# A segment sum over graph nodes: the node number split 391 by 8, with a bf16 one-hot as moving operand

**Profiler page.** One profiled execution on the slowest core, in us unless ns is written; L12 is line 12 of the kernel. 1 busy time (PEld: TensorE's weight loads), 2 busy tenths in 40 slices (PEclk: granted clock), 3 DMA queues, 4 the chain that ended last, 5 costly groups with the idle time before them and its releaser, 6 DMA issues. The chain is left out here.

```text
span 8090.9 us, 120571 instructions
## 1 busy us (share of the span) xinstructions
PE 5735.0 (71%) x33629; PEld 3894.9 (48%) x33630; DVE 5932.4 (73%) x11485; ACT 1608.0 (20%) x2672; POOL 4326.6 (53%) x4145
## 2 busy tenths in 40 slices
PE   3544443474444688886999998455488699999999
PEld 2433332364444455554555555244244466666555
DVE  5766665483333899998999998899400488888898
ACT  0011110011100455553222221143000122222000
POOL 0477776677776677774677777000000477777000
PEclk9999999555555899998999999699899555555899
DMA  2122222331112333334211111122444311112000
GB/s 101 47 62 63 64 64 47 106 77 37 36 37 36 72 84 84 84 82 57 49 44 43 44 44 37 39 110 84 169 181 170 127 32 31 32 32 30 0 0 1
DMA packets 486790, 514.23 MB, mean 64 GB/s; under 512 B 249566, under 2 KB 392806, under 8 KB 476107
## 3 DMA queue, kind: packets, MB, share of 16 engines
q1 hardware_dynamic: 343198, 446.64, 17.8%
q0 software_dynamic: 132160, 43.32, 6.0%
q10 hardware_dynamic: 11232, 21.73, 0.9%
HBM read 415.02 MB, written 96.22 MB: 63 GB/s over the span
## 5 line engine op out<-in xcount | busy, mean ns | idle before, releaser
L1298 POOL DMA_INDIRECT sh_ring<-node,sh_idx x832 | 859.0, 1032 | 1488.7 <-DVE sh_idx L1935 1229.7
L1547 POOL DMA_INDIRECT slots<-sm_rec,sm_row x832 | 898.6, 1080 | 388.7 <-issue 209.1
L1374 POOL DMA_INDIRECT mx_ring<-node,mx_idx x832 | 862.2, 1036 | 322.3 <-issue 248.1
L949 POOL DMA_INDIRECT mid_ring<-typed,mid_idx x832 | 872.9, 1049 | 258.5 <-issue 253.2
L438 POOL DMA_INDIRECT slots<-rank_staged,rank_row_i x800 | 827.8, 1035 | 284.9 <-issue 261.0
L416 PE MATMUL rank_found<-rank_next_sb,rank_hot_hi_t 25*125 25x128 f32 x1600 | 374.3, 422 | 616.2 <-ACT rank_next_sb L398 612.0
L1657 PE MATMUL sm_sums<-sm_both,sm_hot 128*128 128x512 f32 x1664 | 787.7, 596 | 0.4 <-DVE sm_both L1578 0.2
L1154 PE MATMUL mid_sums<-mid_ring,mid_hot_d 128*128 128x17 f32 x1664 | 391.8, 375 | 455.2 <-DMA mid_ring<-typed,mid_idx 442.8
L416 PEld LDWEIGHTS rank_found<-rank_next_sb,rank_hot_hi_t 25*125 25x125 f32 x1600 | 347.4, 324 | 641.9 <-issue 637.5
L1154 PEld LDWEIGHTS mid_sums<-mid_ring,mid_hot_d 128*128 128x128 f32 x1664 | 383.3, 313 | 471.9 <-issue 471.9
L2175 PE MATMUL srl_sums<-srl_outer,srl_hot_lo 128*128 128x400 f32 x1664 | 561.5, 501 | 7.4 <-DVE srl_outer L2157 7.4
(11 more groups left out here) (406 smaller groups left out, 12861.0 us busy)
## 6 DMA issues: line engine op xcount, KB each, us to landing
strips<-near SPq DMA_DIRECT2D x76, 1600.0 KB, 10.3
mx_far<-far_row SPq DMA_DIRECT2D x208, 256.0 KB
rank_key_row<-key_rows SPq DMA_DIRECT2D x100, 488.3 KB
near<-adj_whole SPq DMA_DIRECT2D x175, 256.0 KB, 2.0
sm_low<-low_row SPq DMA_DIRECT2D x208, 128.0 KB
sh_low<-low_row SPq DMA_DIRECT2D x104, 256.0 KB, 3.3
feat_t<-mid_out ACTq DMA_DIRECT2D x104, 204.0 KB
mx_feat<-feat_t SPq DMA_DIRECT2D x208, 102.0 KB
```

What stands on the lines that cost most here:

```text
L949: pool.indirect_dma_start(ring[:, n % DEEP, j, 0:D], None, m.typed, bass.IndirectOffsetOnAxis(ap=idx[:, t:t + 1], axis=0)).then_inc(gather ...
L1298: pool.indirect_dma_start(ring[:, h, j, :], None, table, bass.IndirectOffsetOnAxis(ap=idx[:, h, j:j + 1], axis=0)).then_inc(part, 16)
L1374: pool.indirect_dma_start(ring[:, n % DEEP, j, :], None, m.node40, bass.IndirectOffsetOnAxis(ap=idx[:, t:t + 1], axis=0)).then_inc(gathere ...
L1547: pool.indirect_dma_start(m.slots2, bass.IndirectOffsetOnAxis(ap=row2[:, t:t + 1], axis=0), rec2[:, t, :], None).then_inc(ordered, 16)
```

**Old kernel.**

| what | value |
|---|---|
| time, median of 3 runs | 8085.39 us (8075.77 to 8088.75) |
| span of the profiled execution | 8090.9 us |
| busy: TensorE matmul / weight load / VectorE | 5735.0 / 3894.9 / 5932.4 us |
| busy: ScalarE / GpSimd | 1608.0 / 4326.6 us |
| first and last matmul of the source stage start at | 7523.2 / 8084.2 us |
| granted TensorE clock, 7400 to 7518 us (stage ahead) | 0.50 |
| granted TensorE clock, 7530 to 8084 us (source stage) | 1.00 |

**Task.**

```python
def _L3_gnn_ref(x, edge_index, W1, b1, W2, b2):
    ...
    msg_s = coef[:, None] * jnp.einsum('eij,ej->ei', L_sd, xd)
    msg_d = coef[:, None] * jnp.einsum('eji,ej->ei', L_sd, xs)
    out = x - jnp.zeros_like(x).at[src].add(msg_s) - jnp.zeros_like(x).at[dst].add(msg_d)
    return jax.nn.relu(out)
...
h = jnp.maximum(_layernorm(x, axis=-1), 0.0)
x = x + _L3_gnn_ref(h, edge_index, L3_gnn_W1, L3_gnn_b1, L3_gnn_W2, L3_gnn_b2)
return x
```

**Modification.** The node number is split the other way: its high part has 391 values and its low part 8. In each turn VectorE makes eight bf16 one-hots of 392 columns, one instruction per tile, from an fp16 row of column numbers and a scalar per partition. It splits the messages into three bf16 parts and multiplies each part with the 8-wide one-hot of the low part, which is made for all tiles ahead of the loop, into `outer` (128 x 1024 bf16 per part, the tiles interleaved in pairs). TensorE runs three bf16 matmuls per tile, with 128 columns of `outer` (8 low values times 16 features, two bf16 apart) stationary and the 392-column one-hot moving, all into one PSUM bank. The sum then lies as (low value, feature) by high part, so it is transposed by TensorE in four pieces, and `h` and `x` go through DRAM during the loop to stand in the same layout. `finish` is folded into the stage.

```diff
-def to_sources(nc, m):
-
-    total = NT // TB
+def to_sources(nc, m, out):
+
+    total, HI = NT // TB, 392
+    FULL = 3 * P
     with ExitStack() as ctx:
         sb, ps, sem = makers(nc, ctx, "srl")
         src_i, hi_i, lo_i = (sb(n, [P, NT], I32) for n in ("src_i", "hi_i", "lo_i"))
-        hi, lo, real = sb("hi", [P, NT]), sb("lo", [P, NT]), sb("real", [P, NT])
-        hot_lo, hot_hi = sb("hot_lo", [P, 2, TB, P]), sb("hot_hi", [P, TB, NB])
-        outer = sb("outer", [P, 2, TB, NB * D])
-        sums = ps("sums", [P, 512])
-        step, hi_s, outer_s, used = sem("step"), sem("hi_s"), sem("outer_s"), sem("used")
-        block = ctx.enter_context(nc.Block())
+        hi, real = sb("hi", [P, NT]), sb("real", [P, NT])
+        lo = sb("lo", [P, NT], BF16)
+        eight, iota16 = sb("eight", [P, 8, 2], BF16), sb("iota16", [P, HI], FP16)
+        hot8 = sb("hot8", [P, NT // 2, 8, 2], BF16)
+        value = sb("value", [P, 2, TB])
+        hot = sb("hot", [P, 2, TB, HI], BF16)
+        part, rest = sb("part", [P, 3, TB // 2, D, 2], BF16), sb("rest", [P, TB // 2, D, 2])
+        outer = sb("outer", [P, 2, 3, TB // 2, 8, D, 2], BF16)
+        total_sb, h2, x2 = sb("total_sb", [P, HI]), sb("h2", [P, 4, P]), sb("x2", [P, 4, P])
+        sums, turned = ps("sums", [P, 512]), ps("turned", [P, 4, P])
+        names = ("step", "iota_s", "kept", "moved", "part_s", "outer_s", "used", "all_s", "turned_s", "added", "done", "saved")
+        step, iota_s, kept, moved, part_s, outer_s, used, all_s, turned_s, added, done, saved = map(sem, names)
+        block = ctx.enter_context(nc.Block())
+
+        @block.gpsimd
+        def _(pool):
+            pool.iota(iota16[:, :], pattern=[[1, HI]], base=0, channel_multiplier=0,
+                      allow_small_or_imprecise_dtypes=True).then_inc(iota_s, 1)
+            pool.iota(eight[:, :, :], pattern=[[1, 8], [0, 2]], base=0, channel_multiplier=0,
+                      allow_small_or_imprecise_dtypes=True).then_inc(iota_s, 1)
+
+        @block.sync
+        def _(sp):
+            with nc.allow_non_contiguous_dma(reason="sixteen features of a node"):
+                for k, t in enumerate((m.h, m.x)):
+                    sp.dma_start(m.flat2[k].rearrange("(b q d) -> q b d", q=P, d=D), t[:, :, :]).then_inc(kept, 16)
+            sp.wait_ge(kept, 32)
+            for k, t in enumerate((h2, x2)):
+                rows = m.flat2[k].rearrange("(r c) -> r c", c=P)
+                sp.dma_start(t[:, 0:3, :], rows[0:FULL, :].rearrange("(c q) k -> q c k", q=P)).then_inc(moved, 16)
+                sp.dma_start(t[0:8, 3, :], rows[FULL:FULL + 8, :]).then_inc(moved, 16)
+            sp.wait_ge(done, 2)
+            flat = out.rearrange("n d -> (n d)")
+            last = FULL + 6
+            sp.dma_start(flat[0:FULL * P].rearrange("(c q k) -> q c k", q=P, k=P), x2[:, 0:3, :]).then_inc(saved, 16)
+            sp.dma_start(flat[FULL * P:last * P].rearrange("(q k) -> q k", k=P), x2[0:6, 3, :]).then_inc(saved, 16)
+            sp.dma_start(flat[None, last * P:N * D], x2[6:7, 3, 0:N * D - last * P]).then_inc(saved, 16)
+            sp.wait_ge(saved, 48)
 
         @block.vector
         def _(dve):
             nc.vector.tensor_scalar(real[:, :], m.fields[:, :, LO], 0.0, None, ALU.is_ge)
             nc.vector.tensor_copy(src_i[:, :], m.fields[:, :, SRC]).then_inc(step, 1)
             dve.wait_ge(step, 1)
-            nc.vector.tensor_single_scalar(hi_i[:, :], src_i[:, :], 7, ALU.logical_shift_right).then_inc(step, 1)
-            nc.vector.tensor_single_scalar(lo_i[:, :], src_i[:, :], P - 1, ALU.bitwise_and).then_inc(step, 1)
+            nc.vector.tensor_single_scalar(hi_i[:, :], src_i[:, :], 3, ALU.logical_shift_right).then_inc(step, 1)
+            nc.vector.tensor_single_scalar(lo_i[:, :], src_i[:, :], 7, ALU.bitwise_and).then_inc(step, 1)
             dve.wait_ge(step, 3)
-            nc.vector.tensor_copy(lo[:, :], lo_i[:, :])
             nc.vector.scalar_tensor_tensor(hi[:, :], hi_i[:, :], 1.0, real[:, :], ALU.add, ALU.mult).then_inc(step, 1)
-            dve.wait_ge(step, 4)
+            nc.vector.tensor_copy(lo[:, :], lo_i[:, :]).then_inc(step, 1)
+            dve.wait_ge(iota_s, 2)
+            dve.wait_ge(step, 5)
+            nc.vector.tensor_scalar(hi[:, :], hi[:, :], -1.0, None, ALU.add).then_inc(step, 1)
+            wide = [P, NT // 2, 8, 2]
+            nc.vector.tensor_tensor(hot8[:, :, :, :], lo[:, :].rearrange("q (a t) -> q a t", t=2)[:, :, None, :].to_broadcast(wide),
+                                    eight[:, None, :, :].to_broadcast(wide), ALU.is_equal).then_inc(step, 1)
+            dve.wait_ge(step, 7)
 
             def turn(q, h):
                 n = 2 * q + h
                 now = bass.ds(n * TB, TB)
-                nc.vector.tensor_tensor(hot_hi[:, :, :], hi[:, now][:, :, None].to_broadcast([P, TB, NB]),
-                                        m.iota_row[:, None, 1:NB + 1].to_broadcast([P, TB, NB]), ALU.is_equal).then_inc(hi_s, 1)
+                x = m.parts[:, now, :].rearrange("q (a t) d -> q a d t", t=2)
+                nc.vector.tensor_copy(value[:, h, :], hi[:, now]).then_inc(step, 1)
+                nc.vector.tensor_copy(part[:, 0], x).then_inc(part_s, 1)
                 wait(dve, used, n - 1)
-                nc.vector.tensor_tensor(hot_lo[:, h], lo[:, now][:, :, None].to_broadcast([P, TB, P]),
-                                        m.iota_row[:, None, :].to_broadcast([P, TB, P]), ALU.is_equal)
-                dve.wait_ge(hi_s, n + 1)
-                nc.vector.tensor_tensor(outer[:, h].rearrange("q t (s d) -> q t s d", d=D),
-                                        m.parts[:, now, :][:, :, None, :].to_broadcast([P, TB, NB, D]),
-                                        hot_hi[:, :, :, None].to_broadcast([P, TB, NB, D]), ALU.mult).then_inc(outer_s, 1)
-                dve.wait_ge(outer_s, n + 1)
+                dve.wait_ge(step, n + 8)
+
+                def hots(first):
+                    for j in range(first, first + TB // 2):
+                        nc.vector.tensor_scalar(hot[:, h, j, :], iota16[:, :], value[:, h, j:j + 1], None, ALU.is_equal)
+
+                def outers(k):
+                    shape = [P, TB // 2, 8, D, 2]
+                    flags = hot8[:, bass.ds(n * (TB // 2), TB // 2), :, :][:, :, :, None, :].to_broadcast(shape)
+                    return nc.vector.tensor_tensor(outer[:, h, k], part[:, k, :, None, :, :].to_broadcast(shape), flags, ALU.mult)
+
+                hots(0)
+                dve.wait_ge(part_s, 4 * n + 1)
+                nc.vector.tensor_tensor(rest[:, :, :, :], x, part[:, 0], ALU.subtract).then_inc(part_s, 1)
+                hots(TB // 2)
+                dve.wait_ge(part_s, 4 * n + 2)
+                nc.vector.tensor_copy(part[:, 1], rest[:, :, :, :]).then_inc(part_s, 1)
+                outers(0)
+                dve.wait_ge(part_s, 4 * n + 3)
+                nc.vector.tensor_tensor(part[:, 2], rest[:, :, :, :], part[:, 1], ALU.subtract).then_inc(part_s, 1)
+                outers(1)
+                dve.wait_ge(part_s, 4 * n + 4)
+                outers(2).then_inc(outer_s, 1)
 
             batches(dve, total, 3, 1, turn)
             dve.wait_ge(used, total)
-            nc.vector.tensor_tensor(m.h[:, :, :], m.h[:, :, :], sums[:, 0:NB * D].rearrange("q (b d) -> q b d", d=D),
-                                    ALU.add).then_inc(step, 1)
+            nc.vector.tensor_copy(total_sb[:, :], sums[:, 0:HI]).then_inc(all_s, 1)
+            dve.wait_ge(turned_s, 1)
+            dve.wait_ge(moved, 64)
+            nc.vector.tensor_tensor(h2[:, 0:3, :], h2[:, 0:3, :], turned[:, 0:3, :], ALU.add).then_inc(added, 1)
+            nc.vector.tensor_tensor(h2[0:8, 3, :], h2[0:8, 3, :], turned[0:8, 3, :], ALU.add).then_inc(added, 1)
+            dve.wait_ge(added, 1)
+            nc.vector.scalar_tensor_tensor(x2[:, 0:3, :], h2[:, 0:3, :], 0.0, x2[:, 0:3, :], ALU.max, ALU.add).then_inc(done, 1)
+            dve.wait_ge(added, 2)
+            nc.vector.scalar_tensor_tensor(x2[0:8, 3, :], h2[0:8, 3, :], 0.0, x2[0:8, 3, :], ALU.max, ALU.add).then_inc(done, 1)
 
         @block.tensor
         def _(pe):
@@ -2172,31 +2235,16 @@
                 n = 2 * q + h
                 pe.wait_ge(outer_s, n + 1)
                 for j in range(TB):
-                    last = nc.tensor.matmul(sums[:, 0:NB * D], hot_lo[:, h, j, :], outer[:, h, j, :], start=False, stop=True,
-                                            skip_group_check=True)
+                    for k in range(3):
+                        last = nc.tensor.matmul(sums[:, 0:HI], outer[:, h, k, j // 2, :, :, j % 2].rearrange("q l d -> q (l d)"),
+                                                hot[:, h, j, :], start=False, stop=True, skip_group_check=True)
                 last.then_inc(used, 1)
 
             batches(pe, total, 1, 1, turn)
-
-
-def finish(nc, m, out):
-
-    with ExitStack() as ctx:
-        sb, ps, sem = makers(nc, ctx, "fin")
```

(22 more changed lines are left out.)

**Effect.** New time over old: 0.9885, so faster.

The changed kernel takes 7992.73 us (median of 4 runs, 7981.31 to 7999.74) against 8083.34 us for the kernel before (4 runs). The ratio is 0.9885 with a 95% interval of 0.9874 to 0.9897, a gain of about 93 us (83 to 102). The prediction was 8031 us with a range of 7985 to 8090 us: the direction and the range held, with the time near the lower end of the range, and the gain was larger than the 54 us that were summed.

The account below looks back on a forecast made before the run. The prediction took TensorE's f32 matmuls to bound the last stage, with VectorE taking over: 62 us saved in the loop, some 4 us added at each end, net gain 54 us, giving 8031 us, range 7985 to 8090 us.

Parts of the forecast that it names:

- That TensorE was the limit before, and would hand it to VectorE: Last stage: TensorE busy all of 200 us, VectorE 183.89; without f32 matmuls TensorE waits and VectorE's turn sets the stage.
- TensorE's new work, estimated at 0.165 us a matmul and 4.0 us a turn: Last stage's loop: 24 bf16 matmuls of 392 columns a turn replace f32 matmuls that took 5.4 us a turn.
- VectorE's turn, estimated at 4.8 us: Last stage's loop: products, one-hots and small operations on VectorE sum to 4.8 us a turn, 499 us for 104 turns.
- 62 were summed: Last stage's loop: 499 us for 104 turns is 62 us under the 561.5 us of f32 matmuls.
- the eight one-hots: VectorE, each turn: eight one-hots of 392 columns at an estimated 0.23 us each, 1.8 us.
- The products: VectorE, each turn: three bf16 products of 1024 elements at 0.63 us each, 1.9 us.
- The casts, subtractions and the copy: VectorE, each turn: two casts, two subtractions at 0.23 to 0.29 us and a copy of the scalars, about 1.1 us.
- The two ends, put at 4 us each: Around the loop: one-hot of all tiles ahead adds some 4 us; copy, transposes and second layout behind, some 4 us.
- The way to the other side, bf16 products at the f32 rate: VectorE products about 1.1 us each, turn 6.3 us, time about 8187 us; slower by over 0.2% had 0.14 overall.
- The clock, feared to fall to half: TensorE, idle a sixth of each turn, drops to half clock: turn about 8 us, time near 8350 us; called smaller.

**Why the prediction was right in direction and short on the gain.**

**The main cause.** The stage runs 104 turns, each as long as the longer of TensorE's and VectorE's work. Before, TensorE's f32 matmuls set it, 5.4 us a turn, with VectorE nearly as long (183.89 of 200 us busy). After, TensorE needs about 4.0 us (4.15 us for a burst of 24 matmuls that has waited) and VectorE 4.41 us, and VectorE sets it. The loop fell from 566.5 to 464.4 us. The parts of the change by themselves show that it took both: the new split (391 by 8) alone, in f32, left the time as it was (ratio 0.9992, TensorE busy for all of a 200 us stretch), and the bf16 parts alone with the old split (25 by 128) made it 3% slower (ratio 1.0297), since VectorE then had three products of 1.82 us each. With one of the three products left out of the changed kernel, and TensorE's matmuls kept, the ratio fell from 0.9885 (0.9874 to 0.9897) to 0.9823 (0.9807 to 0.9839).

**That TensorE was the limit before, and would hand it to VectorE:** right. In 200 us after, VectorE is busy for 200.00 and TensorE for 188.58, against 183.89 and 200.00 before.

**TensorE's new work, estimated at 0.165 us a matmul and 4.0 us a turn:** right. With one product left out on VectorE, TensorE was busy without a gap and a turn took 4.01 us.

**VectorE's turn, estimated at 4.8 us:** this is the step that failed. It measured 4.41 us, and 104 times 0.39 us is 41 us, nearly the whole miss: the loop gave 102 us where 62 were summed. Of its three terms the eight one-hots were right (1.8 us estimated; 0.93 us for four in the trace, 1.86 us). The products were 1.8 us and not 1.9 (0.60 us from start to start). The casts, subtractions and the copy were put at 1.1 us by their durations of 0.23 to 0.29 us; they cost 0.75 us, because the changed kernel places each of them between operations that don't wait for it, and the next one then starts 0.08 to 0.20 us after its start. With the same operations put one behind the other, each waiting for the one ahead, the turn was 4.79 us and the kernel about 37 us slower. So the 4.8 us was the price of another order. The prediction read durations for these, where it took the distance from start to start for the one-hots and the busy time per operation for the products. The 0.29 us of a subtraction stands in the trace of the kernel before (292 ns), but not among the rows that the prediction names for it.

The Trainium skill's page "VectorE: DVE Perf Modes", section "The DRAIN you can't avoid", tells of eight chained copies that took as long with a semaphore after each as with one at the end. The number of semaphores did not make the difference here either, as both orders have the same four signals and four waits for the parts in a turn; but a wait right behind the operation that it waits for did cost time. A cast that was waited for at once let the next operation start 0.26 us after its own start, and 0.13 us where an independent operation came next. The section's sentence "A next op that is not held starts earlier" agrees with the trace (0.13 us after the start of a cast that lasts 0.23 us).

**The two ends, put at 4 us each:** ahead of the loop 4.4 us, right (the one-hot of 6656 elements took 3.62 us). Behind it the term was wrong by some 5 us: copy, transposes and new layout end with a span tail of 5.5 us where 6.2 us stood before, 0.8 us less and not 4 us more.

**The way to the other side, bf16 products at the f32 rate:** it did not come. A product of 1024 elements lasted 0.69 us where the f32 one of the new split in f32 lasted 1.22 us, and one of 3200 elements 1.82 us where the f32 one took 3.485. The Trainium skill's page "VectorE: DVE Perf Modes", section "The perf-mode tier table (the rule you actually need)", puts a bf16 `tensor_tensor` at twice the rate of an f32 one, and these durations agree (factors of 1.8 and 1.9).

**The clock, feared to fall to half:** it did not in the changed kernel; the granted clock was 1.00 from 7530 to 7960 us, though TensorE waited about 0.25 us in each turn.

**What to carry to other kernels.**

When two engines are nearly level, price both for every variant: here a change that helped one of them alone gave nothing, and a cut in passes can be paid back on the engine that prepares the operands. Which factor of an outer product is wide decides how often it is paid for. By the column the two cost about the same here (0.23 us for a one-hot of 392 columns, 1.82 us for a product of 3200 elements), but the wide one-hot is made once a turn (1.86 us for eight tiles) and the wide product three times, once for each bf16 part (over 5 us). Price small VectorE operations by the distance between starts, and put independent work between those that depend on each other.

**What the runs showed of the hardware that was not expected.**

With the old split and bf16 parts TensorE's granted clock was 0.85 in the mean of a stretch. Its bursts of 24 matmuls mostly took turns between slow and quick, as in this timeline of TensorE:

```profile
7606.45 6.02 PE L2193 MATMUL srl_sums<-srl_outer,srl_hot_lo 128*128 128x400 bf16 x24 [3.50 <-DVE srl_outer L2166]
7614.02 4.41 PE L2193 MATMUL srl_sums<-srl_outer,srl_hot_lo 128*128 128x400 bf16 x24 [1.55 <-DVE srl_outer L2166]
7621.94 7.22 PE L2193 MATMUL srl_sums<-srl_outer,srl_hot_lo 128*128 128x400 bf16 x24 [3.50 <-DVE srl_outer L2166]
```

Over these three bursts the granted clock was 0.72, 1.00 and 0.58: the quick one ran at 2.4 GHz throughout, the slow ones in part at 1.2 GHz. The bursts start 7.6 or 7.9 us apart whatever the last one took, as VectorE sets the turn, so a quick burst leaves the longer wait behind it. A long wait alone does not make the next burst slow: of 100 of the 104 bursts, the 46 that had waited up to 1.9 us all took 4.41 us, and of the 54 that had waited 3.2 to 3.5 us 47 took 5.6 to 7.2 us, but seven took 4.41 us. What decides among these was not tested. No wait of VectorE in the stage's turns ended with a matmul: its 35.5 us of idleness between turns all ended with its own product, so the trace shows no cost of the slow bursts.

The strided stationary operand loaded about as fast as a dense one: with its elements two bf16 apart, a weight load of 128 columns took 98 ns. The dense low one-hot of the bf16 parts with the old split took 96 ns (median), and a dense load of 128 bf16 columns in an earlier stage of the kernel before 97 ns at a granted clock of 1.00.
